# Moving the decayed state and the weighted B of a two-direction scan from GpSimd to VectorE, with all queues reordered

## Chip, cores and metric

One Trainium2 chip, eight cores, the same program on each with one sequence of the batch. There are no exchanges between cores. The metric is the device time in microseconds (us) of the slowest core.

## What is computed

Per core u is 4096 tokens by 1024 features. Cut to what matters:

```python
xn = layernorm(u)
zxbcdt = xn @ in_proj_w.T               # z 2048, x 2048, B 64, C 64, dt 16
def branch(zxbcdt, ...):                # once forward, once on the reversed tokens
    dt = softplus(dt + dt_bias); A = -exp(A_log)
    x, B, C = silu(causal_conv4([x, B, C]))
    h = h * exp(dt * A) + dt * x * B    # 16 heads, state 128 x 64 each
    y = h . C + D * x
    yz = y * silu(z)
    return yz * rsqrt(mean(yz * yz) + eps) * norm_w
s = (branch(fw) + reverse(branch(bw))) @ out_proj_w.T
g = silu(fp6_blocks(xn) @ fp6_blocks(weight).T + bias)   # blocks of 32
out = u + s * g
```

## The kernel before

The tokens are cut into 32 chunks of 128 (index k), two chunks make a group of 256 (index n). **The first pass** runs over the 16 groups from the end of the sequence (n = 0 to 15, k = 0 to 31): normalization, projection of z, x, B, C and dt, convolution and scan of the backward branch. It stores z, x, B, C, the decays, the quantized tokens and the backward y to device memory. **The second pass** (n = 16 to 31, k = 32 to 63) runs over the groups forward: it loads these, does the forward convolution and scan, adds the backward y, and does the output projection (`o`) and the quantized feed-forward product (`f`). Groups 1 to 8 of the first pass also quantize a tile of the feed-forward weight each (`tile`).

The scan works by chunks. `w` makes the exponents of the decays between tokens of a chunk (TensorE), `ex` their exponential (ScalarE), `em` and `ed` multiply by C.B and add the skip term (VectorE), `y` multiplies by x (TensorE). `s` adds to the same PSUM bank what the state brings: the gated C (`cf`, VectorE) times the state `st`. `gate` (VectorE) multiplies by silu(z), `square` (ScalarE) sums the squares, `guess` (VectorE, three small steps) and `root` (GpSimd, three parts of three small steps) make the reciprocal root, `y` on VectorE applies it. The state goes on by `h`: TensorE multiplies x by the weighted B (`bw`: B of the chunk times one weight per head and token, 128 x 1024 bf16), and `h` on VectorE adds the decayed state (`stmp`: `st` times one decay per partition and 128 columns, 128 x 1024, f32) to that PSUM result. The decays are copied out of the broadcast tile `g` by `de` into `dec` (128 x 8 f32). 62 of the 64 chunks have this step, as each direction's last has no successor. Before the change GpSimd makes both `bw` (L1780) and `stmp` (L1798).

Every engine has its own program, and its order of work is written out by hand: calls such as `h(k)` or `x(p, 3)` in one loop over the groups for each pass, where p = n + 1 is the group being prepared. Every call waits first for what it needs by semaphores, so a call that waits holds up all calls behind it on its engine. All transfers except the initial weights and the `wo_cast` go through SyncE's queue (L1960 plain, L1963 transposing): `xm` turns the convolved x into `xtm`, four quarters a group, `bt` turns B, `spread` loads the decays into `g`, `rows` loads rows of exponents. `wo_cast` (L1824, GpSimd's queue) converts a quarter of the output weight from f32 to bf16 in device memory, in groups 3, 6, 9 and 12. `wo` scales that weight (VectorE and ScalarE) in group 16.

PSUM is shared in rings: `pj` two banks for the projections, `cv` for the convolution, and `sc`, two slots of 1024 columns after `second_slot()`, which `w`, `y`, `h` and two convolution blocks take in turn. ScalarE's `conv` writes into two tiles `cvx`, so block u + 2 waits for the transpose of block u.

The lines that matter here: TensorE x L455, z L467, conv L499, w L532, y L552, s L569, h L587, f L600, o L614; ScalarE x L883, conv L909, ex L967, square L976; VectorE taps L1189, xn L1229, cf L1322, de L1337, em L1345, ed L1353, gate L1373, h L1382, y L1405; GpSimd center L1747, scaled L1758, bw L1780, stmp L1798, root L1812 to L1816. `V.carried(name, k)` is the wait for that step's event of chunk k, counted over the 62 chunks that have it.

Of the kernel before, what the change touches and what calls it, by code (L numbers as in the profile page):

```python
# [250 lines left out]
zero_st bw_out stmp_out nr_b0 nr_b1 halo_out edge_out cen_out xd_out oadd_out fb_zero  # L251
# [144 lines left out]
def tensor_program(e, M, V):  # L396
# [246 lines left out]
    xt_turn(1)  # L643
    dt(0)
    x(0, 0)
# [3 lines left out]
    cum(0)  # L649
    xt_turn(3)  # L650
    x(0, 3)
    x(1, 0)
    x(0, 4)
    x(0, 5)
    x(1, 1)
    x(1, 2)
    x(1, 3)
    xd_turn(0)
    conv(0, 0)
    x(0, 6)  # L660
    x(0, 7)
    x(1, 4)
    x(0, 8)
    x(1, 5)
    conv(0, 1)
    bt_turn()
    x(1, 6)
    cb(0)
    z(0, 0)
    xm_turn(0)  # L670
    conv(0, 2)
    z(0, 1)
    conv(0, 3)
    x(1, 7)
    xm_turn(1)
    conv(0, 4)
    z(0, 2)
    xm_turn(2)
    conv(1, 0)
    xm_turn(3)  # L680
    z(0, 3)
    x(1, 8)
    conv(1, 1)
    xd_turn(1)
    z(1, 0)
    conv(1, 2)
    cb(1)
    z(1, 1)
    second_slot()
    z(1, 2)  # L690
    xd_turn(2)
    conv(1, 3)
    z(1, 3)
    xd_turn(3)
    conv(1, 4)
    z(2, 0)
    w(0, 0)
    z(2, 1)
    w(0, 1)


    for n in range(NG):
# [4 lines left out]
        if n and not last:  # L707
            x(p, 0)
        if n:
            w(k, 0)  # L710
            w(k, 1)
        if not last:
            dt(p)
        if n and not last:
            x(p, 1)
            x(p, 2)
# [17 lines left out]
        y(k + 1, 0)  # L734
        if n and not last:
            z(2 * p, 0)
            conv(p, 0)
        s(k + 1, 0)
        y(k + 1, 1)
# [3 lines left out]
        if n and not last:  # L743
            conv(p, 1)
        h(k + 1)
# [5 lines left out]
        if n and not last:  # L751
            conv(p, 2)
            conv(p, 3)
        if last:
            part_banks()
        if not last:
# [3 lines left out]
            z(2 * p + 1, 2)  # L760
        if n and not last:
            conv(p, 4)
        if last:
            conv(NG, 0)
            conv(NG, 1)
            conv(NG, 2)
            conv(NG, 3)
            cb(NG)
            conv(NG, 4)
# [3 lines left out]
    for g in range(NG):  # L773
# [5 lines left out]
        w(k, 0)  # L779
        w(k, 1)  # L780
        if g:
            o(ci - 2, 0, 0)
# [7 lines left out]
        y(k, 1)  # L790
        if g:
            o(ci - 2, 1, 0)
        s(k, 1)
        h(k)
# [3 lines left out]
        if g:  # L798
            o(ci - 2, 1, 1)
        y(k + 1, 0)  # L800
        f(ci, 0)
        s(k + 1, 0)
# [5 lines left out]
        if g:  # L808
            o(ci - 1, 0, 0)
            o(ci - 1, 0, 1)  # L810
        if not last:
            conv(p, 3)
            conv(p, 4)
        f(ci, 1)
        if g:
            o(ci - 1, 1, 0)
            o(ci - 1, 1, 1)
        f(ci + 1, 0)
# [6 lines left out]
    f(NC - 1, 1)  # L825
# [4 lines left out]
def scalar_program(e, M, V):  # L830
# [172 lines left out]
    std(0)  # L1003
    rates()
    std(1)
    xt_turned(0)
    std(2)
    xt_turned(1)
    x(0, 0)
# [3 lines left out]
    xt_turned(2)  # L1013
    xt_turned(3)
    x(0, 2)
    x(0, 3)
    x(0, 4)
    x(1, 0)
    x(1, 1)
    log_dt(0)  # L1020
    x(1, 2)
    carry_decays(0)
    x(0, 5)
    x(0, 6)
    xd_turned(0)
# [1525 lines left out]
```

## Time and profile before

| | |
|---|---|
| median of 3 runs | 1357.49 us (1353.72 to 1373.87) |
| profiled execution | 1356.93 us |
| its span, slowest of 8 cores | 1355.3 us (cores 1339.8 to 1355.3) |
| busy: TensorE, its weight loads | 1214.4 us, 786.2 us |
| busy: VectorE, ScalarE, GpSimd | 956.6, 816.5, 722.1 us |
| mean granted TensorE clock of the slowest core | 0.962 |

Busy time is the time in which an engine runs an instruction, without issuing of transfers. The median is over whole executions, while rows and views come from the one profiled execution. The span goes from its first to its last instruction. Engines are PE (TensorE), PEld (its weight loads), DVE (VectorE), ACT (ScalarE), POOL (GpSimd), SP (SyncE); a "q" behind the name is the engine's queue of transfers. "[0.76 <-PE ps L569]" behind a row says that the engine was idle for 0.76 us in front of it and what ended this.

### The profile page before, as it was taken

What the parts mean: (1) busy time and instruction counts of PE and PEld (TensorE: products, weight loads), DVE (VectorE), ACT (ScalarE), POOL (GpSimd) and SP (SyncE); (2) the same over time, 40 slices, a digit from 0 to 9 for tenths busy, and PEclk for the clock granted to TensorE, in tenths of its full rate; (3) what the DMA queues carried; (4) which work ended last, traced back from release to release, by engine and by line L of the source; (5) the groups of instructions that cost most, each with busy time, mean ns of one, the idle gap of its engine ahead of it and who ended that gap; (6) DMA issues with size and microseconds to landing.
All of it is one profiled execution on the core that took longest, in us unless ns stands there. A gap on an engine that the chain in (4) does not pass through costs nothing.

```text
span 1355.3 us, 39642 instructions; the slowest of 8 cores (1339.8 to 1355.3 us)
## 1 busy us (share of the span) xinstructions
PE 1214.4 (90%) x13334; PEld 786.2 (58%) x13474; DVE 956.6 (71%) x1579; ACT 816.5 (60%) x1624; POOL 722.1 (53%) x949
## 2 busy tenths in 40 slices
PE   0997999989998998999899468999999999999997
PEld 0764776667666775677666334555545555555553
DVE  1737898879888896787664756777666777766673
ACT  1475666656766766677576466666556666666651
POOL 3333667556765766455562433555545555555553
PEclk9996999989999999999899678999999999999999
DMA  9976699999999899878974999999999999999993
GB/s 179 192 163 104 184 216 201 202 206 224 208 200 217 217 219 177 218 173 181 227 153 136 249 252 245 246 246 243 238 257 242 254 257 259 270 259 252 260 248 109
DMA packets 433008, 290.86 MB, mean 215 GB/s; under 512 B 307039, under 2 KB 377439, under 8 KB 432298
## 3 DMA queue, kind: packets, MB, share of 16 engines
q1 hardware_dynamic: 426122, 275.44, 87.0%
q0 software_dynamic: 6688, 12.88, 6.2%
q8 instruction: 112, 1.84, 0.6%
q14 instruction: 86, 0.70, 0.2%
HBM read 150.19 MB, written 84.94 MB: 173 GB/s over the span
## 4 chain that ended last, share of the span: by engine, by line
PE 61%; SPq 11%; DMA 11%; issue 7%; DVE 5%; ACT 4%; another core or an unknown queue 1%; DVEq 0%; POOL 0%; POOLq 0%; ACTq 0%
PE ps L614 13%; PE ps L467 12%; PE ps L455 11%; PE ps L499 7%; PE ps L600 6%; SPq L1960 5%; SPq L1963 5%; DMA xtm<-cvx 5%; PE ps L552 3%; PE ps L532 2%; PE ps L587 2%; PE ps L569 2%; DMA yz<-u 2%; DVE yz L1373 2%; ACT cvx L909 1%
## 5 line engine op out<-in xcount | busy, mean ns | idle before, releaser
L1812 POOL TENSOR_SCALAR rr<-rr 128x1 f32<-128x1 f32 x192 | 92.2, 480 | 291.9 <-DVE rr L1399 285.1
L455 PE MATMUL ps<-xt,ar 128*128 128x256 bf16 x2048 | 243.1, 277 | 0.0
L614 PE MATMUL ps<-ar 128*128 128x512 bf16 x967 | 226.2, 385 | 11.0 <-DMA ar<-yz 2.5
L909 ACT ACTIVATE cvx<-ps,cbt 128x256 bf16<-128x256 f32 x512 | 200.1, 481 | 54.4 <-PE ps L499 35.6
L467 PE MATMUL ps<-ar,xt 128*128 128x512 bf16 x960 | 220.0, 381 | 7.2 <-issue 4.8
L455 PEld LDWEIGHTS ps<-xt,ar 128*128 128x128 bf16 x2048 | 199.4, 99 | 28.7 <-issue 1.2
L1373 DVE TENSOR_TENSOR yz<-ps,sz 128x1024 bf16<-128x1024 f32 x128 | 154.7, 1219 | 41.4 <-PE ps L569 40.8
L976 ACT ACTIVATE sq<-yz 128x1024 bf16<-128x1024 bf16 x128 | 135.4, 1058 | 71.0 <-DVE yz L1373 70.0
L614 PEld LDWEIGHTS ps<-ar 128*128 128x128 bf16 x1024 | 98.1, 99 | 118.4 <-issue 12.9
L467 PEld LDWEIGHTS ps<-ar,xt 128*128 128x128 bf16 x1024 | 96.3, 98 | 113.8 <-issue 12.7
L499 PE MATMUL ps<-stg,cd 64*64 64x256 bf16 x4000 | 131.2, 275 | 16.0 <-DVE yz L1373 11.1
L1758 POOL TENSOR_TENSOR xd<-v,qs 128x1024 bf16<-128x1024 fp8e4 x40 | 81.6, 2039 | 117.0 <-DVE v L1447 96.2
L967 ACT ACTIVATE e<-ps 128x1024 bf16<-128x1024 f32 x128 | 123.8, 1021 | 18.1 <-PE ps L532 17.7
L883 ACT ACTIVATE stg<-ps 128x512 bf16<-128x512 f32 x122 | 72.8, 597 | 100.1 <-PE ps L455 89.0
L499 PEld LDWEIGHTS ps<-stg,cd 64*64 64x64 bf16 x4000 | 105.4, 108 | 41.5 <-issue 38.3
L600 PE MATMUL ps<-ar,xt 128*128 128x512 bf16 x512 | 123.9, 386 | 5.8 <-issue 3.6
L986 ACT ACTIVATE ar<-ps 128x512 bf16<-128x512 f32 x64 | 38.3, 598 | 148.1 <-remote 97.1
L1798 POOL TENSOR_TENSOR stmp<-st,dec 128x1024 f32<-128x1024 bf16 x62 | 125.2, 2020 | 3.7 <-DVE st L1382 2.4
L1345 DVE TENSOR_TENSOR e<-e,cbm 128x1024 bf16<-128x1024 bf16 x128 | 91.4, 731 | 35.4 <-ACT e L967 35.2
L1322 DVE TENSOR_TENSOR gc<-g,cvb 128x1024 bf16<-128x1024 bf16 x64 | 55.3, 864 | 81.1 <-DMA g<-dl 61.8
L924 ACT ACTIVATE sz<-ps 128x512 bf16<-128x512 f32 x128 | 76.7, 600 | 46.9 <-PE ps L467 46.9
L1747 POOL TENSOR_SCALAR u<-u,stats 128x1024 f32<-128x1024 f32 x30 | 86.4, 2882 | 27.8 <-DVE xn L1229 27.0
(140 smaller groups left out, 1948.3 us busy)
## 6 DMA issues: line engine op xcount, KB each, us to landing
u<-u SPq DMA_DIRECT2D x52, 512.0 KB, 5.3
g<-dl SPq DMA_DIRECT2D x64, 256.0 KB, 5.4
sp_z<-sz SPq DMA_DIRECT2D x32, 512.0 KB, 4.2
sp_y<-yz SPq DMA_DIRECT2D x32, 512.0 KB, 4.9
sz<-sp_z SPq DMA_DIRECT2D x32, 512.0 KB, 6.2
sp_x<-stg SPq DMA_DIRECT2D x61, 256.0 KB, 4.7
stg<-sp_x SPq DMA_DIRECT2D x60, 259.0 KB, 5.9
out<-u SPq DMA_DIRECT2D x22, 512.0 KB, 6.7
```

The lines of the kernel that those rows point to most:

```text
L455: t = e.matmul(slot[:, b * G:(b + 1) * G], M.wx[j - 1][:, k, b * 128:(b + 1) * 128], xt[:, k, :], start=k == 0, stop=k == 7)
L467: t = e.matmul(slot, xt[:, i, c * Q:(c + 1) * Q], M.wz[nq][:, i, :], start=i == 0, stop=i == 7)
L499: t = e.matmul(slot[m * 64:(m + 1) * 64, at:at + G], M.cd[f * 64:(f + 1) * 64, (t0 + i + j) * 4 + k, :], src[f * 64:(f + 1) * 64, w, o:o + G],
L600: e.matmul(slot, M.xdl[ci % 4][:, k, :], M.wf[:, nh * 4:(nh + 1) * 4, k, :], start=k == 0, stop=False)
L614: t = e.matmul(slot, M.yt[ci % 2][:, k, :], M.wo[:, k, nh * 512:(nh + 1) * 512], start=k == 0, stop=k == 15)
L909: e.activation(dst[:, j, :], slot[:, at:at + G], AF.Silu, bias=M.cbt[:, t0 + j:t0 + j + 1]).then_inc(S["conv_out"], 1)
L967: e.activation(M.e[(2 * k + hf) % 4][:], M.bank["w", k, hf], AF.Exp).then_inc(S["e_out"], 1)
L976: e.activation(M.sq[:], M.yz[M.yz_at(k)][:, hf * 1024:(hf + 1) * 1024], AF.Square, scale=DIN ** -0.5, accum_out=M.rr[k % 2][:, hf:hf + 1]) ...
L1345: e.tensor_tensor(e3, e3, M.cbm[k // 2 % 2][:, c * Q:(c + 1) * Q].unsqueeze(1).broadcast_to([128, 8, 128]), op=ALU.mult).then_inc(S["em_ou ...
L1373: e.tensor_tensor(ov, pv, zv, op=ALU.mult).then_inc(S["gate_out"], 1)
L1798: e.tensor_tensor(M.stmp[:].rearrange("p (a q) -> p a q", a=8), M.st[k % 2][:].rearrange("p (a q) -> p a q", a=8), M.dec[k % 2][:].unsquee ...
L1812: e.tensor_scalar(t, y, y, x, op0=ALU.mult, op1=ALU.mult).then_inc(done, 1)
```

## The change

GpSimd no longer makes `stmp` and `bw`. `bw` is the same single product, now on VectorE. `h` on VectorE reads `st`, the decays and the PSUM result and writes the new state directly, in eight operations of 128 columns, each (state times one scalar per partition) plus PSUM. The tile `stmp` stays only as borrowed room at the start, and waits on its event now are on that of `h`.

```diff
     def h(k):
         ...
         dve.wait_ge(V.carried("h_mm", k))
-        dve.wait_ge(V.carried("stmp_out", k))
+        dve.wait_ge(V.carried("de_out", k))
+        if k % NC:
+            dve.wait_ge(V.carried("h_out", k - 1))
+        else:
+            dve.wait_ge(V.one("zero_st", k // NC))
         if k:
             dve.wait_ge(V.half("s_mm", k - 1, 1))
-        e.tensor_tensor(M.st[(k + 1) % 2][:], M.bank["h", k], M.stmp[:], op=ALU.add).then_inc(
-            S["h_out"], 1)
+        for a in range(8):
+            at = slice(a * 128, (a + 1) * 128)
+            t = e.scalar_tensor_tensor(M.st[(k + 1) % 2][:, at], M.st[k % 2][:, at],
+                                       M.dec[k % 2][:, a:a + 1], M.bank["h", k][:, at],
+                                       op0=ALU.mult, op1=ALU.add)
+        t.then_inc(S["h_out"], 1)
+
+    def bw(k):
+        ...
+        e.tensor_tensor(M.bw[k % 2][:].rearrange("p (h n) -> p h n", h=NH),
+                        M.btm[n % 2][:, c, 0:64].unsqueeze(1).broadcast_to([128, NH, 64]),
+                        wt.unsqueeze(2).broadcast_to([128, NH, 64]),
+                        op=ALU.mult).then_inc(S["bw_out"], 1)
```

All five queues are ordered anew. What of it the text below speaks of:

VectorE, first pass: `bw(2 * p)` after `lt(p)` and the first step of quantizing, ahead of `cf(2 * p)`; `bw(2 * p + 1)` ahead of `cf(2 * p + 1)`; `em(k + 1, 0)` ahead of `ed(k, 1)`. Before group 0 the copies `de(0)` and `de(1)` come last:

```diff
     split(0, 2)
-    quantize(("m", 2), range(1, 8))
-    de(0)
+    lt(0)
+    bw(0)
     bias_parts()
     bn(4, 0)
+    quantize(("m", 2), range(1, 8))
     bn(4, 1)
     quantize(("m", 3), range(1, 8))
-    lt(0)
+    mean(4)
+    bw(1)
+    cf(0)
+    cf(1)
+    de(0)
     de(1)
-    cf(0)
-    mean(4)
-    cf(1)
```

In the last group of the first pass:

```diff
+        guess(k + 1, 1)
         y(k)
-        guess(k + 1, 3)
+        if last:
+            skip_diagonals(False)
+            bw(NC)
+            bw(NC + 1)
+            cf(NC)
+        guess(k + 1, 2)
         h(k + 1)
```

VectorE, second pass (excerpt):

```diff
         gate(k, 1)
-        if g == 0:
-            wo(2)
-        ed(k + 1, 1)
-        guess(k, 1)
-        guess(k, 2)
-        if g == 0:
-            wo(4)
-        guess(k, 3)
         h(k)
```

TensorE, second pass (excerpt):

```diff
         y(k, 0)
         s(k, 0)
-        y(k, 1)
         if g:
             o(ci - 2, 1, 0)
+        y(k, 1)
+        h(k)
         s(k, 1)
-        h(k)
+        if g:
+            o(ci - 2, 1, 1)
         if not last:
             conv(p, 1)
             cb(p)
-        if g:
-            o(ci - 2, 1, 1)
         y(k + 1, 0)
+        s(k + 1, 0)
         f(ci, 0)
-        s(k + 1, 0)
         y(k + 1, 1)
         s(k + 1, 1)
```

GpSimd, first pass, after the change from the first root on:

```python
        root(k, 0)
        if n < NG - 2:
            scaled(("m", 2 * n + 4))
        root(k, 1)
        if last:
            halo(NG, 0)
        if n in (3, 6, 9, 12):
            wo_cast((n - 3) // 3, k)
        root(k, 2)
        if last:
            halo(NG, 1)
            halo(NG, 2)
            zero_state(1)
        if n < NG - 2:
            scaled(("m", 2 * n + 5))
        root(k + 1, 0)
        if last:
            halo(NG, 3)
            halo(NG, 4)
        root(k + 1, 1)
        root(k + 1, 2)
```

Before it, `wo_cast` came after `root(k + 1, 0)` and `stmp(2 * p)`, ahead of `bw(2 * p)`.

SyncE, first pass: `bt(p)` comes ahead of `spread(p)` and `rows(p)`, `xm(p, 0)` after them; before, `bt(p)` came after `xm(p, 0)`. Stores of x, z and y and the loads of the last group change places among each other.

## Rows read from the trace of the kernel before

**Rows 1.** The page: busy time of TensorE, engines of the chain that ended last

```profile
PE 1214.4 (90%) x13334; PEld 786.2 (58%) x13474; DVE 956.6 (71%) x1579; ACT 816.5 (60%) x1624; POOL 722.1 (53%) x949
...
PE 61%; SPq 11%; DMA 11%; issue 7%; DVE 5%; ACT 4%; another core or an unknown queue 1%; DVEq 0%; POOL 0%; POOLq 0%; ACTq 0%
```

**Rows 2.** View by windows, three steady groups: us, busy us (instructions), granted clock, DMA

```profile
588.60:629.50 40.90, 40.48 (x481) 29.25 (x482) 30.93 (x63) 29.02 (x64) 24.60 (x31) 1.00 0.85 192
458.80:500.20 41.40, 40.69 (x477) 29.23 (x482) 36.31 (x69) 29.06 (x64) 27.11 (x32) 1.00 0.91 213
1061.60:1095.30 33.70, 32.53 (x353) 18.50 (x358) 24.66 (x32) 20.47 (x37) 18.14 (x27) 1.00 1.09 255
```

**Rows 3.** Chain in order of time, group marks: start us, us, what

```profile
500.20 5.35 PE ps L455 x48
...
547.80 5.34 PE ps L455 x48
...
588.66 5.35 PE ps L455 x48
...
1061.65 3.62 PE ps L614 x16
...
1095.35 3.62 PE ps L614 x16
```

**Rows 4.** View by lines, VectorE: xcount, busy us, mean ns, idle before

```profile
L1382 DVE TENSOR_TENSOR st<-ps,stmp 128x1024 bf16<-128x1024 f32 x62 | 75.6, 1220 | 26.8 <-PE ps L587 26.5
...
L1322 DVE TENSOR_TENSOR gc<-g,cvb 128x1024 bf16<-128x1024 bf16 x64 | 55.3, 864 | 81.1 <-DMA g<-dl 61.8 <-ACT cvx L909 15.2 <-POOL hal L1741 4.0
...
L1189 DVE TENSOR_TENSOR cd<-ii,cwt 128x768 bf16<-128x768 bf16 x12 | 11.5, 976 | 6.0 <-DMA cwt<-cw 6.0
...
L1269 DVE COPY sm<-ps 128x128 f32<-128x128 f32 x16 | 4.6, 286 | 4.1 <-PE ps L438 4.1
```

**Rows 5.** Timeline of VectorE in a steady group: start us, us, what

```profile
457.06 1.21 DVE L1382 TENSOR_TENSOR st<-ps,stmp 128x1024 bf16<-128x1024 f32 x1
458.19 0.21 DVE L1276 TENSOR_TENSOR sm<-sm 128x64 f32<-128x64 f32 x1
```

**Rows 6.** View by lines, GpSimd; timeline of GpSimd and VectorE at one moment

```profile
L1798 POOL TENSOR_TENSOR stmp<-st,dec 128x1024 f32<-128x1024 bf16 x62 | 125.2, 2020 | 3.7 <-DVE st L1382 2.4 <-DVE dec L1337 1.2
...
L1780 POOL TENSOR_TENSOR bw<-btm,wfw 128x1024 bf16<-128x1024 bf16 x31 | 60.7, 1959 | 7.0 <-DMA btm<-cvb 7.0
L1780 POOL TENSOR_TENSOR bw<-btm,w 128x1024 bf16<-128x1024 bf16 x31 | 59.3, 1912 | 2.2 <-ACT btm L841 1.9 <-DMA btm<-cvb 0.2
...
489.86 1.90 POOL L1780 TENSOR_TENSOR bw<-btm,w 128x1024 bf16<-128x1024 bf16 x1
...
490.13 2.17 DVE L1229 TENSOR_SCALAR xn<-u,stats 128x1024 bf16<-128x1024 f32 x1
```

**Rows 7.** Timeline of GpSimd, waits of TensorE, chain: the weight cast

```profile
513.15 1.91 POOL L1758 TENSOR_TENSOR xd<-v,qs 128x1024 bf16<-128x1024 fp8e4 x1 [1.92 <-DVE v L1447]
...
527.47 0.82 POOL L1827 DMA_DIRECT2D wob<-wo  x1
...
PE ps L587 <- DMA xtm<-cvx: 12.6, 4, 5.0
...
528.18 14.70 DMA xtm<-cvx
```

**Rows 8.** Between the passes: timeline of TensorE, chain in order of time

```profile
777.64 1.47 PE L499 MATMUL ps<-stg,cd 64*64 64x256 bf16 x32 [2.08 <-POOL stg L1724]
...
794.48 5.88 DMA ar<-wob
```

**Rows 9.** Second pass: chain in order of time, timeline of TensorE

```profile
873.80 0.45 PE ps L552 x8
...
1120.15 1.07 PE L499 MATMUL ps<-stg,cd 64*64 64x256 bf16 x32 [0.74 <-DVE yz L1373]
```

**Rows 10.** The timeline of VectorE at the start

```profile
88.79 1.82 DVE L1337 CAST dec<-g 128x8 f32<-128x8 bf16 x1 [17.05 <-DMA g<-dl]
```

More of the change, by code:

```diff
@@ L714, in tensor_program @@
         if n and not last:
+            x(p, 0)
             x(p, 1)
+        if n:
+            w(k, 1)
+        if last:
+            part_banks()
+        if n and not last:
             x(p, 2)
@@ L744, in tensor_program @@
             conv(p, 1)
+            z(2 * p, 0)
+            conv(p, 2)
         h(k + 1)
@@ L765, in tensor_program @@
             conv(NG, 1)
+        if not last:
+            z(2 * p + 1, 2)
+        if last:
             conv(NG, 2)
+            cb(NG)
             conv(NG, 3)
-            cb(NG)
             conv(NG, 4)
@@ L1129, in scalar_program @@
             conv(NG, 1)
+        if not last:
+            z(2 * p + 1, 2)
+        if last:
             conv(NG, 2)
@@ L1528, in vector_program @@
         last = p == NG
+        if not last:
+            dt_in(p)
         if n < NG - 2:
@@ L1550, in vector_program @@
             differences(p)
-        em(k + 1, 0)
-        if not last:
             split(p, 0)
@@ L1946, in gpsimd_program @@
             oadd(ci - 1, 1)
-        if not last:
-            stmp(2 * p)
     oadd(NC - 2, 0)
@@ L2270, in sync_program @@
         last = p == NG
-        if last:
-            xl(0)
-            x_load(NG, 0)
         if n and n < NG - 1:
             xd(("m", 2 * n + 3))
+        if 1 <= n <= 8:
+            tile(n - 1)
+        if n and n < NG - 1:
+            xd_store(("m", 2 * n + 3))
+        if last:
+            ffn_load()
+            xl(0)
+        if n:
+            y_store(k - 1)
+        if last:
+            mask_load()
         if n and not last:
@@ L2316, in sync_program @@
         if last:
+            z_load(NC)
+        if not last:
+            rows(p)
+        if n and not last:
+            xm(p, 0)
+        if last:
+            xl(1)
+            x_load(NG + 1, 0)
+            bt(NG)
+        if n and not last:
+            bc_store(p)
+        if last:
             spread(NG)
-        if n and not last:
-            x_store(p, 2)
-            xm(p, 0)
         if n < NG - 2:
@@ L2419, in sync_program @@
             out(ci - 1)
[L2420 to L2425 removed]
+        if g < NG - 2:
+            x_load(p + 1, 3)
         yt(k + 1)
```

609 lines of the change are left out of this document (277 added, 332 removed).

## Prediction

> **What bounds the kernel now.** I read the page first. TensorE is busy 1214.4 of 1355.3 us, VectorE 956.6, GpSimd 722.1, and TensorE alone makes 61% of the chain that ended last [rows 1]. So 141 us of idle TensorE are all that a change of other engines can win. The view by windows shows where they are not: a first-pass group has TensorE busy 40.48 of 40.90 us, one with the quantizing of a weight tile 40.69 of 41.40, a second-pass group 32.53 of 33.70 [rows 2]. The marks in the chain give the same periods: 40.86 us (547.80 to 588.66) and 33.70 us (1061.65 to 1095.35) [rows 3]. In such a group the matrix work sets the time. VectorE is at 30.93 of 40.90 us without a tile, but at 36.31 of 41.40 with one (groups 1 to 8), so there only 5.1 us are free per group [rows 2]. One group in the marks is long: 500.20 to 547.80 is 47.60 us, 6.7 more than 40.86 [rows 3]. In it GpSimd issues a quarter of the weight cast at 527.47, and the transpose of x issued at 528.18 lands 14.70 us later; the h matmuls wait for such a transpose four times, 12.6 us, up to 5.0 [rows 7]. Four casts times some 6 us make about 24 us. The rest of the idle time lies at the start and between the passes.
>
> **The change, part by part.**
>
> *GpSimd loses* 62 decayed states, 125.2 us, and 62 weighted Bs, 60.7 + 59.3 us: 245 us [rows 6]. It is not the bound, so this is worth only what VectorE and the casts get from it.
>
> *VectorE gains the weighted B,* 62 products of 1024 elements with one operand repeated innermost. The nearest row is that of the taps, the same form with 768 elements, at 976 ns [rows 4]; 256 more at one per cycle of 0.96 GHz, the pace that 1220 ns for 1024 leave room for, is about 1.22 us. Bounds: 0.86 us, the product of 1024 with a repeat further out, and 1.30 (976 x 1024/768) [rows 4]. In a queue each costs less: the add into the state starts at 457.06, lasts 1.21, and the next starts at 458.19, after 1.13 [rows 5]. So the start of one hides 0.08 of the one before, and the product costs 1.14 us.
>
> *VectorE's state step* was one operation from PSUM at 1220 ns and becomes eight of 128 columns. The nearest row is the copy of 128x128 from PSUM, 286 ns [rows 4]; less 0.08 it is 0.21, and eight in a row are 1.7 us, 0.6 more than the 1.13 in a queue. Bounds: no extra, and 8 x 0.286 = 2.3 us, 1.2 more, if nothing overlaps. I take 0.6, as independent operations overlap in this queue [rows 5].
> The Trainium skill speaks against eight short operations (VectorE: DVE Perf Modes, "The TRN2 errata"): each instruction with its source in SBUF pays a fixed latency of about 150 cycles, so that many small tiles pay it many times. By that rule alone the estimate would be 8 x 278 cycles, 2.3 us, the upper bound.
>
> *Together* VectorE gets 2 x (1.14 + 0.6) = 3.5 us per group, 107 us in all. Something comes back. At 489.86 GpSimd starts a weighted B that ends at 491.76; VectorE's normalization starts at 490.13 and ends at 492.30, 0.54 us after it, though it is otherwise short: it stood behind it [rows 6]. Four such GpSimd operations go per group. The relief lies between nothing and 4 x 1.63 = 6.5 us; one such meeting in two or three is likely, and I take 1 us per group, well to the low side, since the weighted B now meets GpSimd's remaining work itself.
> The Trainium skill (SBUF — State Buffer, "Who interferes with whom") states an exclusive lock on the port pair that VectorE and GpSimd share, where the loser fully blocks, and counts a product of two SBUF operands among what contends; the trace agrees with the blocking.
>
> *First-pass groups with a tile.* VectorE 36.3 + 3.5 - 1.0 = 38.8 of 40.9 us. TensorE's 40.9 still bound, but 2.1 us are all that is left for waits that are not absorbed: the scaled tile of GpSimd, the transposed B, the broadcast decays. I take 0.4 us for each of the eight groups, +3. The longer state step itself is covered: between the h matmuls and the s matmuls that need the state stand four x blocks. Without that cover it would be the 0.6 us. Other first-pass groups, 34 of 41 us: nothing.
>
> *Second pass.* VectorE 24.7 + 3.5 of 33.7: not the bound, but the path of the state is short. After s(k,1) TensorE now has an o half (half of 3.62, 1.8), a conv block (1.07), cb, and y (0.45), about 3.4 us, before s(k+1,0) [rows 3, 9]. VectorE in that time has the gate (the same form as the add, 1.13), the state (1.7) and two handovers: about 3.1. It fits by 0.3; with 2.3 us for the state it would wait 0.3, with a slower one it would wait in full. On the other side f(ci,0) now stands between s(k+1,0) and y(k+1,1), and the conv block no longer stands directly behind the gate, where it waited 0.74 [rows 9]. Of the 1.17 us of idle time per group [rows 2] I give back 0.4, times 15: -6, between -11 and +10.
>
> *The casts* came behind root(k+1,0) and the state product of the next group. They now follow root(k,1), and ahead of that stands scaled, which ran from 513.15 to 515.06, while the cast was issued at 527.47 [rows 7]: some 12 us earlier. Transposes issued behind one were 14.70 us under way [rows 7]. It now meets the transposes of quarters 1 and 2, on whose landing ScalarE's conv(p,4) waits, and behind that the x and z evictions which free TensorE's banks. The wait moves more than it goes. Between -24 and +24 us; I take -2.
>
> *Between the passes.* The state step of chunk 32 stood behind a wo product that waited for 5.88 us of transfer [rows 8]; now two of them come after it: -3. Against it, bw(32) stands ahead of guess(31,2) and y(31) and waits for the transposed B; GpSimd's root(31,0) waits for guess, and the edges of conv(16,3) are behind that root, where TensorE waited 2.08 before [rows 8]: +3. Sum 0, -8 to +8.
>
> *The start.* VectorE idled 17.05 us in front of the first decay copy [rows 10]; the two copies now come last, so the quantizing behind them moves up. TensorE had other work for most of it: -3, between -8 and +2.
>
> *The remaining moves* (SyncE's stores, loads and transposes; bt ahead of the broadcasts) issue the same transfers. B's transpose now comes ahead of spread, which costs the gated C some 1 us of waiting on VectorE, counted above.
>
> **Sum.** +3 - 6 - 2 + 0 - 3 = -8. The span of 1355.3 becomes 1347; the profiled execution was 1356.93, 1.6 above its span, and 0.6 below the median of 1357.49. So 1349 us.
>
> **The rivals.**
> (A) The forecast: TensorE stays the bound, 1349, own range 1335 to 1368.
> (B) VectorE becomes the bound where a tile is quantized. Place: the queue of VectorE in groups 1 to 8. It decides from 40.9 us of work plus unabsorbed waits per group. For it: only 5.1 us were free; 36.3 + 3.5, 1.2 more if the eight operations don't overlap, and no relief make 41.0, and 2 to 3 us of waits for B, the decays and the scaled tile 43 to 44. Against it: most waits are tied to TensorE and shrink when VectorE is late. Price: 3 us x 8 = 24, and the second pass at +10 in place of -6: 1349 + 24 - 3 + 16 = 1386.
> (C) The casts and transfers come clear of each other: -24 instead of -2, and the start and the change of passes at their best (-8 for each, in place of -3 and 0): 1349 - 22 - 5 - 8 = 1314. Against it: transposes are issued through most of a group. Half to two thirds of that gain is likelier than all of it; I put the case at 1328.
> (D) The order of transfers is worse: B's or x's transpose lands late enough that VectorE stands in its own queue in front of bw(2p), with em, y and h behind. Each us late is 1 us in groups 1 to 8; 2 us there and the casts at +8: 1349 + 16 + 10 = 1375.
> That the change does nothing is the middle of (A): -8 us of 1357 is within what can be told.
>
> **Chances.** A 0.58, B 0.18, C 0.13, D 0.11. 2% is 27 us, about what a measurement of this kernel can tell from no change: faster below 1331, slower above 1384. Faster: most of C, 0.10, and a sliver of A, 0.01. Slower: B 0.15, D 0.04. Same 0.70. The range of 8 in 10 reaches to C's value and B's, 1326 to 1387; what is left out is half of each.
>
> **What would show it.** Right: first-pass groups at 40.9 us between the same marks, second-pass at 33.0 to 33.5, eight operations at 0.29 each but 1.7 in sum, VectorE busy near 1035 (956.6 + 107 - 31), the four cast groups still some 6 us longer each. Wrong by B: groups 1 to 8 at 43 or more while groups 10 to 13 stay at 40.9, and TensorE waiting for e, the gates or the state. By C: four cast groups at 41. By D: idle time of VectorE in front of the weighted B, released by the transposed B. A state step above 2.3 us would break the second pass's term: s waiting for st in each group.

## The result, and the profile after

The changed kernel takes 1409.15 us (1406.51 to 1417.89, 4 runs) against 1362.05 us (1353.72 to 1373.87) for the kernel before, measured with it: 1.032, 95% interval 1.026 to 1.038. It is slower, by about 43 us of 1362 by this ratio (the medians are 47 apart). That lies outside the predicted range of 1326 to 1387. The profiled execution has a span of 1404.9 us, 49.6 above that of before. The page of the changed kernel: busy time, and the chain that ended last by engine, to be held against [rows 1].

```profile
PE 1239.4 (88%) x13474; PEld 786.7 (56%) x13474; DVE 1029.9 (73%) x2075; ACT 825.6 (59%) x1626; POOL 486.5 (35%) x825
...
PE 44%; DVE 15%; issue 13%; DMA 11%; SPq 11%; ACT 3%; DVEq 1%; POOL 1%; POOLq 0%; ACTq 0%
```

GpSimd gave up 236 us of busy time. TensorE's share of the chain fell from 61% to 44%, VectorE's rose from 5% to 15%. Next, the view by windows of four groups, with the columns of [rows 2]: one without a tile, one with a tile, one of the second pass, and one in which a quarter of the weight cast runs.

```profile
610.70:652.80 42.10, 41.54 (x487) 29.21 (x484) 35.76 (x78) 29.47 (x64) 18.50 (x28) 1.00 0.84 192
471.60:516.60 45.00, 41.66 (x485) 29.08 (x482) 41.89 (x89) 29.66 (x64) 21.84 (x33) 1.00 0.83 197
1089.60:1123.40 33.80, 33.18 (x363) 18.50 (x358) 25.75 (x49) 20.60 (x38) 10.84 (x22) 1.00 1.11 256
516.60:566.80 50.20, 41.75 (x488) 29.29 (x485) 38.52 (x82) 29.11 (x64) 19.73 (x31) 0.97 0.92 185
```

In this group with a tile, VectorE is now busy 41.9 of 45.0 us and TensorE idles for 3.3. It was 36.3 of 41.4 and 0.7. The second pass has kept its period.

Such a stretch is one group of one core. Rows 1 also show that the profile of before has only 13334 of TensorE's 13474 matmuls for its slowest core, so that core's idle time was read too large. Core 4 of the same execution has them all. Its first-pass group without a tile and a second-pass group, and below them the first-pass group without a tile after the change:

```profile
597.12:637.98 40.86, 40.86 (x484) 29.23 (x480) 31.05 (x63) 29.00 (x64) 24.69 (x31) 1.00 0.83 192
1064.79:1098.53 33.74, 32.94 (x363) 18.51 (x359) 24.13 (x33) 20.38 (x38) 18.17 (x26) 1.00 0.99 250
...
637.51:679.89 42.38, 41.36 (x483) 29.24 (x481) 35.63 (x79) 29.49 (x63) 18.59 (x28) 1.00 0.83 183
```

Before, then, TensorE had no idle time at all in the first group and 0.8 us in the second. After, it is itself busy 0.5 us longer in the first, at the same clock; kernel 7 below, with the new order alone, shows 41.3 us of 41.6. Why its own work takes longer in this order was not found.

To see where the 49.6 us lie, I use the matmuls that open each group's C.B product (`cb`, L511) as marks. Those of groups 2, 15, 18 and 31 start in the timeline of the changed kernel's TensorE at these times:

```profile
175.75 0.28 PE L511 MATMUL ps<-cvb 128*128 128x128 bf16 x2
...
770.84 0.28 PE L511 MATMUL ps<-cvb 128*128 128x128 bf16 x2
...
886.41 0.28 PE L511 MATMUL ps<-cvb 128*128 128x128 bf16 x2
...
1330.86 0.28 PE L511 MATMUL ps<-cvb 128*128 128x128 bf16 x2
```

| stretch | before | after | difference |
|---|---|---|---|
| start, to the mark of group 2 | 165.7 | 175.8 | +10.1 |
| first pass, group 2 to 15 (13 intervals) | 563.9 | 595.1 | +31.2 |
| of these, the four intervals with a cast | 187.7 | 201.9 | +14.2 |
| around the change of passes, 15 to 18 | 108.5 | 115.6 | +7.1 |
| second pass, 18 to 31 | 444.6 | 444.4 | -0.2 |
| tail | 72.6 | 74.0 | +1.4 |

What TensorE waits for now is told by the view of waits (us in total, times, longest); first the rows of TensorE, then one of ScalarE:

```profile
PE ps L450 <- ACT sz L928: 21.4, 4, 6.3
PE ps L552 <- DVE e L1359: 18.7, 19, 4.1
PE ps L587 <- DVE yz L1379: 15.5, 30, 2.4
PE ps L552 <- DVE yz L1379: 11.9, 10, 2.5
PE ps L499 <- POOL stg L1771: 8.1, 1, 8.1
...
ACT cvx L913 <- DMA xtm<-cvx: 53.4, 14, 8.8
```

The first line is the four casts: ScalarE's convolution waits for a transpose, its z eviction stands behind that, and TensorE finds no bank. The three below are VectorE's; of them 9.1, 5.0 and 8.1 us lie in the first pass. The fifth is the change of passes.

The moved work itself, in the view by lines of VectorE (count, busy us, mean ns of one, idle before), and in the timeline of one group:

```profile
L1395 DVE SCALAR_TENSOR_TENSOR st<-st,dec,ps 128x128 bf16<-128x128 bf16 x496 | 133.0, 339 | 0.0
...
L1417 DVE TENSOR_TENSOR bw<-btm,w 128x1024 bf16<-128x1024 bf16 x31 | 37.9, 1223 | 0.8 <-DMA btm<-cvb 0.8
...
L1311 DVE COPY lts<-ltt 56x512 bf16<-56x512 bf16 x16 | 19.5, 1216 | 11.4 <-DMA ltt<-spl 11.4
```

```profile
484.74 2.14 DVE L1395 SCALAR_TENSOR_TENSOR st<-st,dec,ps 128x128 bf16<-128x128 bf16 x8
486.81 0.21 DVE L1282 TENSOR_TENSOR sm<-sm 128x64 f32<-128x64 f32 x1
```

The weighted B is where it was put. The state step keeps the queue for 2.07 us (484.74 to 486.81) where the one addition kept it for 1.13 [rows 5]: 0.94 more, not 0.6.

### The profile page after: what moved, and what is told of

Its sections match the earlier page's. It is cut to its first block, busy times and chain, and to the rows that moved or that the text cites. A ratio compares the mean times of both kernels' runs of the same rounds, so it can differ in the third digit from the quotient of the medians.

```text
span 1404.9 us, 40072 instructions; the slowest of 8 cores (1384.8 to 1404.9 us)
## 1 busy us (share of the span) xinstructions
PE 1239.4 (88%) x13474; PEld 786.7 (56%) x13474; DVE 1029.9 (73%) x2075; ACT 825.6 (59%) x1626; POOL 486.5 (35%) x825
## 4 chain that ended last, share of the span: by engine, by line
PE 44%; DVE 15%; issue 13%; DMA 11%; SPq 11%; ACT 3%; DVEq 1%; POOL 1%; POOLq 0%; ACTq 0%
PE ps L614 11%; PE ps L467 8%; PE ps L600 6%; SPq L1946 6%; PE ps L455 6%; SPq L1943 5%; PE ps L499 4%; DMA xtm<-cvx 4%; DVE st L1395 4%; DVE yz L1379 3%; PE ps L532 2%; DMA yz<-u 2%; DVE e L1359 2%; DMA ar<-yz 2%; PE ps L552 1%
## 5 line engine op out<-in xcount | busy, mean ns | idle before, releaser
L614 PE MATMUL ps<-ar 128*128 128x512 bf16 x1024 | 240.9, 381 | 11.6 <-DMA ar<-yz 6.3
L467 PE MATMUL ps<-ar,xt 128*128 128x512 bf16 x1024 | 234.9, 382 | 1.7 <-ACT sz L928 1.7
L1794 POOL TENSOR_SCALAR u<-u,stats 128x1024 f32<-128x1024 f32 x30 | 91.9, 3065 | 210.6 <-DVE xn L1235 210.6
L614 PEld LDWEIGHTS ps<-ar 128*128 128x128 bf16 x1024 | 94.4, 98 | 124.2 <-issue 20.8
L499 PE MATMUL ps<-stg,cd 64*64 64x256 bf16 x4000 | 134.8, 277 | 12.6 <-POOL stg L1771 8.1
L1805 POOL TENSOR_TENSOR xd<-v,qs 128x1024 bf16<-128x1024 fp8e4 x40 | 81.8, 2045 | 167.3 <-DMA xd<-xd 76.0
L1351 DVE TENSOR_TENSOR e<-e,cbm 128x1024 bf16<-128x1024 bf16 x128 | 97.6, 764 | 49.6 <-ACT e L971 49.6
L1395 DVE SCALAR_TENSOR_TENSOR st<-st,dec,ps 128x128 bf16<-128x128 bf16 x496 | 133.0, 339 | 0.0
L600 PE MATMUL ps<-ar,xt 128*128 128x512 bf16 x512 | 124.4, 387 | 4.1 <-ACT ar L990 4.1
L552 PE MATMUL ps<-xtm,e 128*128 128x128 bf16 x1024 | 82.3, 226 | 30.8 <-DVE e L1359 18.7
L552 PEld LDWEIGHTS ps<-xtm,e 128*128 128x128 bf16 x1024 | 68.7, 102 | 49.4 <-issue 38.3
```

Source lines behind the costliest of these rows:

```text
L467: t = e.matmul(slot, xt[:, i, c * Q:(c + 1) * Q], M.wz[nq][:, i, :], start=i == 0, stop=i == 7)
L499: t = e.matmul(slot[m * 64:(m + 1) * 64, at:at + G], M.cd[f * 64:(f + 1) * 64, (t0 + i + j) * 4 + k, :], src[f * 64:(f + 1) * 64, w, o:o + G],
L552: t = e.matmul(slot[:, j * 512 + a * 128:j * 512 + (a + 1) * 128], et[:, (2 * a + j) * 128:(2 * a + j + 1) * 128], xg[:, hf * 8 + 2 * a + ...
L600: e.matmul(slot, M.xdl[ci % 4][:, k, :], M.wf[:, nh * 4:(nh + 1) * 4, k, :], start=k == 0, stop=False)
L614: t = e.matmul(slot, M.yt[ci % 2][:, k, :], M.wo[:, k, nh * 512:(nh + 1) * 512], start=k == 0, stop=k == 15)
L1351: e.tensor_tensor(e3, e3, M.cbm[k // 2 % 2][:, c * Q:(c + 1) * Q].unsqueeze(1).broadcast_to([128, 8, 128]), op=ALU.mult).then_inc(S["em_ou ...
```

## The experiments

Theory: VectorE's added time, 2 x (2.07 - 1.13) + 2 x 1.14 = 4.2 us a group, makes it the bound. Rival: the new order of the queues makes the loss. Each ratio below is to the kernel before on the same chip, with its 95% interval. The stretches are those of the table above, from the profile of that kernel. Each stretch is that of one core in one execution. In the median of the eight cores the first pass before takes 561.8 us and the change of passes 105.9; after, 586.4 and 112.0. So differences of a few us between two rows of this table are not read. Second-pass stretches of 448 to 465 us appear in both families of kernels where the one of before has 444.6, with scattered intervals of 35 to 43 us, and I read nothing from them; in kernel 7 nearly every one of the thirteen intervals is 37 to 38 us.

| kernel | ratio | start | first | change | second |
|---|---|---|---|---|---|
| before | 1 | 165.7 | 563.9 | 108.5 | 444.6 |
| + state (1) | 1.011 (1.002 to 1.020) | 167.6 | 578.5 | 107.7 | 450.6 |
| + weighted B (2) | 1.074 (1.067 to 1.081) | 167.3 | 658.2 | 115.2 | 450.9 |
| + both (3) | 1.088 (1.079 to 1.097) | 173.9 | 675.7 | 108.8 | 453.6 |
| bt early (4) | 1.018 (1.009 to 1.026) | 167.3 | 575.2 | 122.7 | 450.8 |
| bt early + weighted B (5) | 1.011 (1.005 to 1.017) | 171.7 | 566.1 | 118.5 | 447.6 |
| bt early + both (6) | 1.030 (1.019 to 1.041) | 172.9 | 595.6 | 123.6 | 464.9 |
| after | 1.032 (1.026 to 1.038) | 175.8 | 595.1 | 115.6 | 444.4 |
| its order, no product moved (7) | 1.054 (1.048 to 1.059) | 175.7 | 594.3 | 113.2 | 488.0 |
| its order, only the state moved (8) | 1.041 (1.035 to 1.047) | 176.9 | 606.7 | 114.5 | 462.8 |
| after, state as one addition (9) | 1.018 (1.011 to 1.026) | 174.8 | 582.8 | 110.8 | 443.9 |
| after, `ed` cut (10) | 1.019 (1.012 to 1.025) | 177.3 | 578.5 | 109.5 | 450.9 |
| before, `ed` cut (11) | see below | 165.2 | 561.8 | 99.8 | 455.2 |

**The moved products in the old order (1 to 3).** `h` as in the changed kernel, and `bw` as there:

```diff
         if not last:
+            bw(2 * p)
             cf(2 * p)
...
         if not last:
+            bw(2 * p + 1)
             cf(2 * p + 1)
```

> Only the decayed state is moved, as eight operations on VectorE; the weighted B stays on GpSimd, and the order of before stands. Theory: 1.9 us more VectorE time per group, 38.2 of 41 us busy in groups 1 to 8, so these 1 to 2 us longer; in all 1.006 to 1.014 of before, 1370 to 1381. Rival (order): 1.00 +- 0.005. Third reading (the path through the state, not the sum of VectorE's work): second-pass groups longer by up to 0.9 each, 14 us.

> Only the weighted B is moved to VectorE; the decayed state stays on GpSimd with the add on VectorE; order of before. Theory: 2.3 us more VectorE time per group, groups 1 to 8 at 38.6 of 41 us, 1 to 2 us longer each; in all 1.006 to 1.015 of before, 1370 to 1382, and this plus the run with the state alone is less than the run with both, as the bound is crossed only by the two together. Rival (order): 1.00 +- 0.005.

> Both products on VectorE, written as in the changed kernel, but every queue in its order of before. Theory (VectorE's added time, 2 x (2.07 - 1.13) + 2 x 1.14 = 4.2 us per group, makes it the bound in the groups with a weight tile): groups 1 to 8 some 3 us longer each, 1 us in the others of the first pass, no change in the start; in all 1385 to 1400 us, 1.02 to 1.03 of the kernel before. Rival (the new order of the queues makes the loss, the moved work is nearly free): within 0.6% of before, 1355 to 1370.

The state alone takes the time that the theory gave, but not where it put it: the six groups with a tile and no cast are 0.5 us longer each (42.8 against 42.3), the four with a cast 2.8 each (199.0 against 187.7 us in all). The weighted B alone is far off both expectations: 101 us where 8 to 20 were expected. In this order the two losses about add up (1.1 and 7.4% against 8.8). Its view of waits, VectorE:

```profile
DVE bw L1402 <- DMA btm<-cvb: 137.3, 25, 12.1
```

That is the mechanism of rival D of the prediction at full size. On GpSimd this product had waited for its transpose almost nowhere (7.0 and 2.2 us in all [rows 6]), as it was wanted late. On VectorE everything of the next group stands behind it.

**B's transpose early (4 to 6).** On SyncE:

```diff
+        if n and not last:
+            bt(p)
         if not last:
             spread(p)
...
         if n and not last:
             xm(p, 0)
-        if n and not last:
-            bt(p)
```

> Both products on VectorE and the order of before on every queue, but for one thing: SyncE issues the transpose of B ahead of the broadcast of the decays, as the changed kernel does. The run without that lost 8.8% and showed VectorE's weighted B waiting for B's transpose 137 us in all. Theory (that wait is the loss beyond VectorE's added time): first-pass groups fall from 51 us to 43 to 45, the total to 1.020 to 1.035 of before, near the changed kernel's 1.032. Rival (other parts of the old order don't go with the moved products): stays above 1.05.

> Only the weighted B on VectorE (the decayed state stays on GpSimd), order of before but B's transpose ahead of the broadcasts on SyncE. Theory (with its transpose early the weighted B costs VectorE only its 2.3 us per group): 1.008 to 1.018 of before, against 1.074 for the same kernel with the late transpose. Rival (the early transpose or the weighted B's place costs as much as the state): 1.02 or more.

> The kernel before with B's transpose ahead of the broadcasts on SyncE and nothing else changed. Theory (the transposed B has slack of tens of us on GpSimd, the broadcasts come 1 to 2 us later): 0.997 to 1.005 of before. Rival (the later broadcasts delay the gated C on VectorE, and with it s): 1.008 or more.

In kernels 4 to 6 B's transpose is moved up in the same way between the passes, and in the second pass ahead of the loads of `x_load(p + 1, 0)` and `bc_load(p + 1)`, so what follows is the price of all these moves. With both products moved, this one transfer takes the time from 1.088 back to 1.030, the changed kernel's level: so the rest of the new order neither makes nor saves much there. But the early transpose is not free, against my expectation: alone, in the kernel before, it costs 1.8%. Its waits of VectorE and of ScalarE, the same kinds that were 61.8 us [rows 4] and 17.7 us before, and the longest of TensorE at the change of passes:

```profile
DVE gc L1322 <- DMA g<-dl: 105.8, 26, 9.3
...
ACT cvx L909 <- DMA xtm<-cvx: 50.2, 25, 17.1
...
PE ps L499 <- DMA stg<-sp_x: 9.9, 1, 9.9
```

The row of before for ScalarE:

```profile
ACT cvx L909 <- DMA xtm<-cvx: 17.7, 13, 5.0
```

The broadcasts and the transposes of x that now follow it come later. Most of its loss lies in the first pass (+11.3) and around the change of passes (+14.2). The three ratios also show that the weighted B has no cost of its own to be carried from one order to another: 7.4% with the late transpose, nothing that can be told with the early one (1.011 against 1.018). The state on top of both costs some 2%, which can't be told from the 1.1% that it cost alone.

**The new order without the moved products (7, 8).** `bw` and `stmp` are put back on GpSimd at their places of before, in the changed kernel.

> The changed kernel with the weighted B back on GpSimd, at GpSimd's places of before; the eight operations of the state stay on VectorE, the new order too. Takes 2.4 us per group from VectorE. Theory (VectorE is what groups 1 to 8 wait for): 1 to 2.5 us back in each of these, 10 to 20 in all, 1.017 to 1.025 of before. Rival (order alone): no change, or slower where the weighted B now waits behind GpSimd's roots.

> The new order of all queues with both products left on GpSimd (at GpSimd's places of before): the order alone. Theory (order and moved work cost little apart and the loss is VectorE's added time): 1.000 to 1.015 of before. Rival (the new order is made for a lighter GpSimd, and GpSimd's products stand in it ahead of what VectorE waits for): 1.03 or more, worse than the changed kernel, as the run with the weighted B alone back on GpSimd was, 1.041.

Both of the theory's expectations fail. The order alone loses 5.4%, more than the change. In the second pass VectorE now waits for GpSimd:

```profile
DVE ar L1468 <- POOL u L1827: 43.5, 6, 7.3
```

(waits of VectorE between 883 and 1332 us). The additions to the output stand behind the weighted Bs on GpSimd, and TensorE's output blocks behind those: the stretch is 488.0 us. The first pass is 594.3 us long, as in the changed kernel, though VectorE has 4 us less of the moved work per group. So the 31 us of the first pass don't have one cause: with the products on GpSimd or on VectorE, this order is that long. VectorE's busy time fell far less than the moved work: in the six groups with a tile and no cast it is 39.3 us in the mean, where it was 37.0 before and is 40.4 after the change. So in this order VectorE's operations take longer, with no product moved to it. What each product brings when it moves, within this order, is a gain: 1.054, 1.041, 1.032.

What GpSimd's product can cost VectorE is to be seen in kernel 8. The quantizing product of a tile took 1225 ns in the mean in the changed kernel (2010 before). Here it takes 2460, by the view by lines; the timelines of GpSimd and of VectorE show one case:

```profile
L1462 DVE TENSOR_TENSOR v<-yz,qs 128x1024 fp8e4<-128x1024 f32 x10 | 24.6, 2460 | 1.0
...
436.85 1.90 POOL L1794 TENSOR_TENSOR bw<-btm,w 128x1024 bf16<-128x1024 bf16 x1
438.73 1.31 POOL L1808 TENSOR_SCALAR rr<-rr 128x1 f32<-128x1 f32 x1
...
437.06 2.77 DVE L1462 TENSOR_TENSOR v<-yz,qs 128x1024 fp8e4<-128x1024 f32 x1
```

VectorE's product comes 0.2 us behind the start of GpSimd's and ends 1.08 us after its end; GpSimd's next step of one column, elsewhere 0.34 us, then lasts until VectorE is done. So moving the weighted B brings real relief, and this is part of the gain from kernel 8 to the changed one. Which operation of VectorE stands depends on what meets what: in kernel 7 this product takes 1226 ns again, and a step of 64 columns (`sm<-dtall`, L1256) 1353 where it is 209 after the change.

**Is VectorE what the first pass waits for? (9 to 11).** Kernel 9 leaves the decay out and makes the state in one addition; 10 and 11 cut `ed` to one head in eight.

```diff
-        for a in range(8):
-            ...
+        e.tensor_tensor(M.st[(k + 1) % 2][:], M.bank["h", k], M.st[k % 2][:],
+                        op=ALU.add).then_inc(S["h_out"], 1)
```

```diff
+        e3, dd = e3[:, 0:1, :], M.ddiag[:, hf * 8:hf * 8 + 1, :]
-        e.tensor_tensor(e3, e3, M.ddiag[:, hf * 8:(hf + 1) * 8, :], op=ALU.add).then_inc(
+        e.tensor_tensor(e3, e3, dd, op=ALU.add).then_inc(
```

> The changed kernel with its new order, but the eight operations of the state made one addition of 1024 columns: the decay of the state is left out of the computation. It takes 0.9 us per state from VectorE, 1.9 per group. Theory: 20 to 30 us back, mostly in groups 1 to 8, so 1378 to 1390 us, 1.012 to 1.020 of before. Rival (order): nothing back, 1402 to 1412.

> The changed kernel with the addition of the diagonals to e (L1359) cut to one head in eight: the skip term of seven heads in eight is left out. Takes about 2 us per group from VectorE, whose work each group has four times at 0.69, and nothing from the other engines. Theory (VectorE is what the first pass waits for since the change): groups 1 to 8 fall from 44 to 46 us to 42 to 44, 15 to 25 us in all, to 1.013 to 1.021 of before. Rival (waits on transfers and on GpSimd set the period, VectorE's share doesn't matter): 0 to 5 us, 1.028 to 1.032.

> The same cut in the kernel before: the skip term of seven heads in eight is left out. Theory (TensorE bounds it, VectorE has room): 0 to 8 us, 0.994 to 1.000. Rival (VectorE was already near the bound before the change): 10 to 20 us less, 0.985 to 0.993.

Taking 0.94 us per state away gives 12 us in the first pass, and 1.4% in all; taking `ed` away gives 17. The same cut in the kernel before gives 2 us there. Kernel 11's four runs scatter too far for a ratio (1356.27, 1358.88, 1380.61 and 1453.20 us beside a median of 1367.27), and a gain of 0.6 to 0.8%, as the two lowest would give, is not excluded; its marks show no more than 2 us in the first pass. The windows of one tile group of kernels 9 and 10:

```profile
463.90:506.20 42.30, 41.03 (x484) 29.21 (x485) 38.22 (x72) 29.33 (x64) 20.82 (x29) 1.00 0.93 210
```

```profile
464.30:507.10 42.80, 41.72 (x487) 29.16 (x484) 39.44 (x88) 29.66 (x65) 20.89 (x32) 1.00 0.96 212
```

42.3 and 42.8 us where it was 45.0. The means over the six intervals with a tile and no cast, slowest core, say the same:

| kernel | VectorE busy | interval |
|---|---|---|
| before, `ed` cut (11) | 35.7 | 42.3 |
| before | 37.0 | 42.3 |
| after, state as one addition (9) | 37.7 | 42.4 |
| after, `ed` cut (10) | 37.7 | 42.5 |
| + state (1) | 38.4 | 42.8 |
| its order, no product moved (7) | 39.3 | 44.8 |
| after | 40.4 | 44.5 |

So since the change VectorE's own time sets these groups, and before it did not. In the median of the eight cores the six intervals together take 255.3 us before, 262.7 after, and 255.1 in both of kernels 9 and 10. In kernel 9 the nine intervals without a cast fall from 393.2 to 378.6 us, 2.4 above before; the four with a cast stay (204.2). The casts are another matter.

**The casts (12 to 15).** Kernel 12 puts `wo_cast` back behind `root(k + 1, 0)`; 13 and 14 cut it into sixteen pieces, in the changed kernel and in the one before; 15 lays those of 14 otherwise:

```diff
-        e.dma_start(out=dr["wob"][:, b * 4:(b + 1) * 4, :], in_=dr["wo"][:, b * 4:(b + 1) * 4, :],
-                    max_dma_last_dim=4096).then_inc(S["d_wo%d" % b], 16)
+        e.dma_start(out=dr["wob"][:, i:i + 1, :], in_=dr["wo"][:, i:i + 1, :],
+                    max_dma_last_dim=4096).then_inc(S["d_wo%d" % (i // 4)], 16)
...
-        if n in (3, 6, 9, 12):
-            wo_cast((n - 3) // 3, k)
+        if n < 14:
+            wo_cast(n, k)
```

Groups 9 and 13 have one more piece, behind `root(k + 1, 2)`. Kernel 15 has one in groups 0 to 5 and two in groups 10 to 14.

> The changed kernel with the four quarters of the weight cast issued where before issued them, behind the first root step of the second chunk. Theory (the earlier cast costs 3 us in each of its groups): these four groups fall from 49.7 us to 47 on average, 8 to 14 us in all, 1.022 to 1.026 of before. Rival (the cast's group is long wherever it stands): within 3 us of the changed kernel, 1.029 to 1.034.

> The changed kernel with its weight cast in sixteen pieces in place of four, as in the run of before with such pieces, which took 0.988. Theory (the cast's size makes the long groups in either kernel): 12 to 25 us less, 1.014 to 1.024 of before. Rival (with VectorE the bound, transposes that come sooner win nothing): 1.028 to 1.034.

> The kernel before with its weight cast in sixteen pieces of one block in place of four of four blocks, one or two per group, in groups 0 to 13. Theory (a transpose issued behind a quarter of the cast waits some 12 us, a piece a quarter as large only some 3, and that is hidden): the four long groups lose their 6 us and no other gains more than 0.5, 15 to 24 us in all, 0.982 to 0.990 of before. Rival (the bytes in flight beside the transposes cost what they cost, however cut): 0.997 to 1.005.

> The kernel before with the cast in sixteen pieces, kept out of groups 6 to 9 and laid two to a group in groups 10 to 14, where no weight tile is quantized. Theory (a piece costs only where VectorE is nearly full, in groups 1 to 8): groups 10 to 14 stay at 40.9 to 42 us with two pieces, and the time is 0.980 to 0.988 of before, some 4 us under the run with even pieces. Rival (two pieces in one group meet as one large one): these groups 43 us or longer, 0.988 or more.

| kernel | ratio | first pass |
|---|---|---|
| after, cast at its old place (12) | 1.028 (1.023 to 1.034) | 597.6 |
| after, sixteen pieces (13) | 1.010 (1.004 to 1.016) | 564.6 |
| before, sixteen pieces (14) | 0.988 (0.984 to 0.992) | 553.5 |
| before, sixteen, none in groups 6 to 9 (15) | 0.989 (0.981 to 0.996) | 548.1 |

The place of the cast gives nothing back: kernel 12's four cast intervals are 49.7, 48.9, 49.8 and 52.8 us, and in the median of the eight cores its first pass is as long as that of the changed kernel (586.6 and 586.4 us). Cutting it does. In pieces, the changed kernel's first pass is 30 us shorter and within 1 us of the kernel before. VectorE is as loaded as ever: the six intervals with a tile and no quarter stay at 44.0 us, and 28 of the 30 us lie in the four that held one. The edit cuts the pieces smaller and spreads them over fourteen groups at once; which of the two does it was not separated, as four small pieces in one group were not tried. The window of the same group as 516.60 to 566.80 above, in kernel 13, and the transfers of the cast in the changed kernel and in kernel 13 (KB each, median us to landing):

```profile
502.40:546.90 44.50, 41.53 (x484) 29.13 (x482) 38.70 (x82) 29.47 (x63) 19.27 (x26) 1.00 0.90 182
```

```profile
wob<-wo POOLq DMA_DIRECT2D x4, 1024.0 KB, 12.9
```

```profile
wob<-wo POOLq DMA_DIRECT2D x16, 256.0 KB, 6.1
```

In the changed kernel the transposes of x issued behind a quarter are long, as one at 550.44 in the chain, like one of before [rows 7]:

```profile
550.44 14.02 DMA xtm<-cvx
```

The longest such transpose takes 14.5 us in the changed kernel and 8.6 in kernel 13 (14.7 before, and still 12.4 in kernel 14). TensorE pays twice for the wait. It idled for 6.30 us ahead of 566.75, and its granted clock fell to the lower of its two levels (1.2 GHz) for 6.8 us from 564.1 on. It is busy 43.6 us in that interval. All four cast intervals have one such stretch. Kernel 13 has none in the first pass. The interval in both kernels:

```profile
545.03:595.43 50.40, 43.55 (x483) 30.27 (x481) 35.00 (x79) 29.25 (x63) 16.34 (x29) 0.93 0.85 178
...
530.75:573.79 43.04, 41.42 (x484) 29.25 (x481) 35.75 (x79) 29.45 (x63) 19.00 (x30) 1.00 0.92 195
```

Kernel 14 is the fastest of all, faster than the kernel before by 1.2%. Kernel 15 asked whether a piece costs only where a tile is quantized. Four of its five intervals with two pieces take 40.9 to 41.5 us, as expected; the fifth is the first of the change of passes, 46.2 us where it was 45.7 before. The whole can't be told from kernel 14.

**Change of passes and start (16, 17).** Kernel 16 moves `bw(32)`, `bw(33)` and `cf(32)` behind the last guess; 17 has the order of before ahead of the first loop on all five queues.

```diff
-            bw(NC)
-            bw(NC + 1)
-            cf(NC)
         guess(k + 1, 2)
         h(k + 1)
...
         guess(k + 1, 3)
+        if last:
+            bw(NC)
+            bw(NC + 1)
+            cf(NC)
```

> The changed kernel with bw(32), bw(33) and cf(32) of VectorE moved behind the last guess of chunk 31, between the passes. Theory (they hold the guess until B's transpose has landed, GpSimd's root waits for that, and the halo behind the root keeps TensorE 8.1 us): the two intervals around the last first-pass group fall from 70.3 us to 63 to 67, in all 3 to 7 us less, 1.026 to 1.030 of before. Rival (the loads of the second pass set this stretch): no change, 1.032.

> The changed kernel, all queues in its order in the loops, but in the order of before ahead of the first loop (with the two first weighted Bs on VectorE there too). Theory (the new order at the start costs 8 to 10 us): the first B product of the loop comes at 166 us after the start of the span instead of 175.8, and the total falls by 8 to 10, to 1.024 to 1.027 of before. Rival (the start is long because of the products themselves, VectorE waits there for B's transpose): mark stays at 174 or later.

Kernel 16: 1.029 (1.022 to 1.035), not to be told from 1.032 as a whole. The wait of TensorE for the halo is gone, but another has taken its place, on all eight cores (8.6 to 10.5 us): the next convolution block waits for ScalarE, and this for a transpose of x.

```profile
828.73 1.07 PE L499 MATMUL ps<-sbc,cd 64*64 64x256 bf16 x16 [8.83 <-ACT cvx L913]
```

The stretch around the change of passes is 108.1 us in place of 115.6. That can't be put down to the edit: kernel 12, without it, has 107.5, and in the median of the eight cores the stretch is 109.7 us in kernel 16, 109.5 in kernel 12, 112.0 in the changed kernel and 105.9 before. So the halo is a wait that stands there, and not shown to be what the stretch costs. Kernel 17: 1.026 (1.016 to 1.036), with the mark of group 2 at 178.2: the order ahead of the loop is not what makes the start long. With the products moved it is long in either order (172.9, 173.9), and it is long in the new order with neither moved (175.7); each product alone adds only 2. Of the 10.1 us, 3.9 lie ahead of the mark of group 1 (95.1 against 91.2 us) and 6.2 behind it. What in groups 0 and 1 does it stays open.

## Why the prediction was wrong, by its steps

The sum said -8 us, and the profiled execution is 49.6 longer. By stretches this is +17.0 in the first-pass groups without a cast, +14.2 in those with one, +10.1 at the start, +7.1 between the passes, +1.4 in the tail and -0.2 in the second pass. No rival had 1409 as its price; B's 1386 came nearest. The steps:

- **What bounds the kernel before** held: 2 us in the first pass for 2 us less VectorE work per group (kernel 11). But the 141 us of idle TensorE, and the 0.4 and 1.2 us per steady group, were read on a core of whose matmuls 140 are missing in the profile: without a tile there was nothing to win, in the second pass 0.8.
- **The weighted B**, 1.22 us: measured 1.22.
- **The state step**, +0.6 in the queue: measured +0.94, against an upper bound of 1.2. The overlap of 0.08 held for short operations too: one is 339 ns and they start 0.26 apart. What was too small is the single operation, taken at the 286 ns of a copy [rows 4]. The rule of the Trainium skill that was weighed (VectorE: DVE Perf Modes, "The TRN2 errata") gave 2.3 us by estimate and the trace gives 2.14: it was nearer than my term.
- **The relief**, 1.0 us per group: the total was more, its place was wrong. VectorE's busy time should be 956.6 - 75.6 + 133.0 + 75.6 = 1089.6 without any relief, and is 1029.9: 60 us back. For the 4.3 us added per group, VectorE's busy time between marks grew by 1.8 in the second pass (slowest cores, 23.9 to 25.7), by 3.4 in the six groups with a tile and no cast (37.0 to 40.4; 2.4 in the median of the cores) and by 4.3 in the three without either (28.8 to 33.1), where nothing came back. Against the relief, the copy `lts` (L1311) moved to where GpSimd's scaled tile runs: 278 ns before, 1350 now in the median. That VectorE's busy time in all came out as forecast, 1029.9 for 1035, is luck: 133 us were added for 107, and 60 came back for 31.
- **First-pass groups with a tile**, +0.4 each: the step that failed most. The prediction held that 38.8 us of VectorE's work still fit under TensorE's 40.9, with the waits absorbed. Measured are 40.4 us in the mean, and 2.3 us more for each of the six groups without a cast. In the one shown, 36.3 + 4.3 + 1.3 is 41.9 us of work, above TensorE's 41 to begin with, and 3 us of handovers come on top. That is rival B, and its marks came true: 43.7 to 45.7 us with a tile and no cast, TensorE waiting for e and the gates. Groups without either are not at 40.9 but at 41.5 to 42.4, of which some 0.5 us is TensorE's own longer work. B's price of 3 us a group was somewhat high; its 1386 was short because start, casts and change of passes went the wrong way in it too.
- **"The remaining moves issue the same transfers"**, with B's transpose ahead of the broadcasts at 1 us of VectorE's waiting: this was a second failure of equal size. That move alone costs 1.8% (kernel 4), the whole order alone 5.4% (kernel 7), 43 us of it in a second pass that the change as made doesn't have. It is also what makes the weighted B possible on VectorE: without it rival D's wait is 137 us. I priced the waits of the moved product in its new place and not those of the transfers it displaced.
- **The second pass**, -6: measured 0. The wait of 0.74 in front of the convolution went (9.6 us in 13 times), and one of 0.5 for the gate in front of h came (6.3 us in 13 times); of the idle time that was to be won, a third was not there.
- **The casts**, -2 between -24 and +24: measured +14, with the reading "the wait moves more than it goes" right and the sign open. The wait now goes through ScalarE.
- **Between the passes**, 0 (+3 for the halo): measured +7. The halo held TensorE 8.1 us instead of 2.08, 6 more, but with that wait taken away (kernel 16) a transpose of x holds it as long. The chain that was named is one of two, and what the stretch costs stays open.
- **The start**, -3: measured +10. That the de copies are out of the way earned nothing; the cause of the rest was not found.

So VectorE's time and the cast's transfers are shown to carry part of the loss, and the order another part; start and change of passes, 17 us of the 49.6, are not explained. The causes don't divide the loss between them: take VectorE's time away and 1.4% returns, cut the cast and some 2% returns, and in the old order with one transfer moved the loss is the same 3%. That near the bound each late thing is paid in full that had been covered fits this, and no run shows it by itself.

## What to carry to other kernels

When a product moves to an engine whose queue is in the path, first look up what it waits for and how late that comes, then what each transfer costs that must be moved up for it: here that was worth more than the product's own time. An engine with 5 us free of 41 does not take 4 us more: here groups kept their length up to some 38 us of VectorE's work and were 2 us longer from 39 on. And a transfer of 1 MB in the way of small ones is to be cut into pieces and spread before anything else is reordered: of the edits here that leave the computation whole it was the only one that won in both kernels. Last, before idle time is promised to a change, the matmuls of the core that it is read on are to be counted.

## What the runs showed of the hardware

Eight operations of 128 columns, state times a scalar plus PSUM, take 2.14 us in a row, one by itself 339 ns. A VectorE product of two SBUF operands that meets GpSimd's weighted B stood until that was done, and GpSimd's next step until VectorE was (2.77 us in place of 1.22, and 1.31 in place of 0.34, kernel 8). This agrees with the exclusive lock that the Trainium skill states (SBUF — State Buffer, "Who interferes with whom"), in both directions. Four transfers of 1 MB landed after 12.9 us in the median (14.1 before), sixteen of 256 KB after 6.1 to 7.5. Each of the four waits of TensorE of 4.6 to 6.3 us in the first pass went with 6.8 us at the lower clock level.
